# Spline tiles 6 to 18 in groups of four bases over 128x2048, with the next group's clamp between the second product and the last step

## The diff under test

Tiles 0 to 5 and tile 19 stay as they were. Tiles 6 to 18 take their bases in two groups of four, so clamps, squares, ramp, products and last steps work on 128x2048, with half as many instructions. The distances stay 512 wide; those of the second group go to a new place behind the other buffers. A clamp of one group is issued between the second product and the last step of the group before. In five tiles (7, 9, 12, 14, 16) the second group's clamp is a 2048-wide ramp on ScalarE; in the other eight both clamps are VectorE's. The outer loops over chunks are unrolled; the inner ones step by two tiles. The first lines of the cut diff are sizes and places, then ScalarE's part, then VectorE's.

```diff
+FIRST_WIDE = 6
...
+        da_wide = (x.rearrange("p (b n) -> p b n", n=CH),
+                   arena[:, WIDE:WIDE + 2 * GB * CH].rearrange("p (b n) -> p b n", n=CH))
...
+        def half(t, i):
+
+            return t[:, 2 * i:2 * i + 2].rearrange("p a b n -> p (a b) n")
...
+            def wide_ramp(n):
+
+                act.wait_ge(s_a3, NBAS * (n + 1))
+                act.wait_ge(s_d5, 2 * NG * n)
+                nc.scalar.activation(half(neg, 1), da_wide[1], ACT.Relu, bias=kn[:, 1:2], scale=-1.0)\
+                    .then_inc(s_wide1, 1)
+
+            def wide_squares(n, i, ramped=False):
+
+                act.wait_ge((s_wide0, s_wide1)[i], n - FIRST_WIDE + 1)
+                act.wait_ge(s_bas, NG * (n - 1) + 2 * (i + 1))
+                nc.scalar.activation(half(outer, i), half(neg, i), ACT.Square).then_inc(s_uv, 2)
+                nc.scalar.activation(half(inner, i), half(neg, i), ACT.Square, bias=kn[:, 7:8] if ramped else kn[:, 1:2],
+                                     scale=2.0).then_inc(s_uv, 2)
+
+            def wide_distances(n, src, i):
+                for k in range(2 * GB):
+                    knot = 2 * GB * i + k + 2
+                    nc.scalar.activation(da_wide[i][:, k, :], src, ACT.Abs, bias=neg_knots[:, knot:knot + 1]).then_inc(s_a3, 1)
+
+            def wide_job(n, src, before):
+
+                ring_free(n)
+                if before == "narrow":
+                    squares(n - 1, NG - 2)
+                    ramp(n - 1)
+                    squares(n - 1, NG - 1)
+                silu(n, src)
+                wide_distances(n, src, 0)
+                if before == "ramped":
+                    wide_ramp(n - 1)
+                if before != "narrow":
+                    wide_squares(n - 1, 1, before == "ramped")
+                wide_distances(n, src, 1)
+                wide_squares(n, 0)
+
...
+                    for c in range(2, NC):
+                        wide_job(hidden_tile(c), chunk(xn, c), "narrow" if c == 2 else "clamped")
+                        h_out(c - 1)
+                        n0 = output_tile(c - 1)
+                        act.wait_ge(s_h3, MT * c)
+                        with act.Fori(0, MT // 2) as k:
+                            wide_job(n0 + 2 * k, hidden_features(2 * k), "clamped")
+                            wide_job(n0 + 2 * k + 1, hidden_features(2 * k + 1), "ramped")
+                    h_out(NC - 1)
+                    n0 = output_tile(NC - 1)
+                    act.wait_ge(s_h3, MT * NC)
+                    wide_job(n0, hidden_features(0), "clamped")
+                    wide_job(n0 + 1, hidden_features(1), "ramped")
+                    wide_job(n0 + 2, hidden_features(2), "clamped")
+                    job_after_wide(n0 + 3, hidden_features(3))
...
+            def wide_clamped(n, i):
+                dve.wait_ge(s_a3, NBAS * n + 2 * GB * (i + 1))
+                nc.vector.tensor_scalar(half(neg, i), da_wide[i], kn[:, 1:2], kn[:, 1:2], ALU.min, ALU.subtract)\
+                    .then_inc((s_wide0, s_wide1)[i], 1)
+
+            def wide_basis(n, i, ramped=False, between=None):
+
+                at = NG * n + 2 * i
+                dve.wait_ge(s_uv, 2 * at + 2)
+                nc.vector.tensor_tensor(half(outer, i), half(outer, i), half(neg, i), ALU.mult).then_inc(s_d5, 2)
+                dve.wait_ge(s_uv, 2 * at + 4)
+                nc.vector.scalar_tensor_tensor(half(inner, i), half(neg, i), kn[:, 0:1], half(inner, i),
+                                               ALU.subtract if ramped else ALU.add, ALU.mult).then_inc(s_d5, 2)
+                if between is not None:
+                    between()
+                dve.wait_ge(s_d5, 2 * at + 4)
+                unused(n, 2 * (i + 1))
+                o = ring[:, bass.ds(n % RING, 1), 1 + 2 * i * GB:1 + 2 * (i + 1) * GB, :].rearrange("p o k n -> p (o k) n")
+                if ramped:
+                    nc.vector.scalar_tensor_tensor(o, half(inner, i), 0.0, half(outer, i), ALU.max, ALU.subtract, reverse1=True)\
+                        .then_inc(s_bas, 2)
+                else:
+                    nc.vector.scalar_tensor_tensor(o, half(inner, i), 0.0, half(outer, i), ALU.min, ALU.subtract)\
+                        .then_inc(s_bas, 2)
+
+            def wide_job(n, before, ramp=False):
+
+                if before == "narrow":
+                    for g in range(NG - CUBE_LAG, NG):
+                        cubes(n - 1, g)
+                        if g == NG - 1:
+                            wide_clamped(n, 0)
+                        splines(n - 1, g)
+                else:
+                    wide_basis(n - 1, 1, before == "ramped", lambda: wide_clamped(n, 0))
+                wide_basis(n, 0, between=None if ramp else lambda: wide_clamped(n, 1))
...
-                with dve.Fori(2, NC) as c:
-                    job(hidden_tile(c))
-                    h_jobs(c - 1, output_tile(c - 1))
+                for c in range(2, NC):
+                    wide_job(hidden_tile(c), "narrow" if c == 2 else "clamped")
+                    n0 = output_tile(c - 1)
+                    with dve.Fori(0, MT // 2) as k:
+                        wide_job(n0 + 2 * k, "clamped", ramp=True)
+                        wide_job(n0 + 2 * k + 1, "ramped")
                     add_out(c - 2)
-
-                job(output_tile(NC - 1))
-                job(output_tile(NC - 1) + 1)
+                n0 = output_tile(NC - 1)
+                wide_job(n0, "clamped", ramp=True)
+                wide_job(n0 + 1, "ramped")
                 add_out(NC - 2)
-                with dve.Fori(2, MT) as k:
-                    job(output_tile(NC - 1) + k)
+                wide_job(n0 + 2, "clamped")
+                job_after_wide(n0 + 3)
                 for g in range(NG - CUBE_LAG, NG):
                     cubes(TILES - 1, g)
```

More of the change, by code:

```diff
@@ L50 @@
 ARENA = 36864
+WIDE = RING * (NBAS + 1) * CH + MT * CH + 3 * NBAS * CH
 W_0, W_QKV, W_G1 = 0, P, 4 * P
@@ L213, in build @@
                   "l1_residual", "t2_ready"))
-        s_a3, s_rp, s_ramp, s_uv, s_d5, s_bas, s_th, s_silu, s_used, s_h0ps, s_h3, s_o3, s_gen = map(
-            sem, ("dist_ready", "clamped_ready", "ramp_ready", "squares_ready", "cubes_ready", "splines_ready",
+        s_a3, s_rp, s_ramp, s_wide0, s_wide1, s_uv, s_d5, s_bas, s_th, s_silu, s_used, s_h0ps, s_h3, s_o3, s_gen = map(
+            sem, ("dist_ready", "clamped_ready", "ramp_ready", "wide_clamped0", "wide_clamped1", "squares_ready", "cubes_ready", "splines_ready",
                   "features_ready", "silu_ready", "operands_used", "first_h_ps", "h_ready", "out_ready", "general_steps"))
@@ L240, in behind, with narrow_before @@
                 what(n - 1, g + NG - lag)
+        def narrow_before(n):
+            return n if n < FIRST_WIDE else FIRST_WIDE
+        def half(t, i):
+            return t[:, 2 * i:2 * i + 2].rearrange("p a b n -> p (a b) n")
         def chunk(t, c):
@@ L577, in squares @@
                 if g < NG - 1:
-                    act.wait_ge(s_rp, (NG - 1) * n + g + 1)
+                    act.wait_ge(s_rp, (NG - 1) * narrow_before(n) + g + 1)
                     knot_bias = kn[:, 1:2]
                 else:
-                    act.wait_ge(s_ramp, n + 1)
+                    act.wait_ge(s_ramp, narrow_before(n) + 1)
                     knot_bias = kn[:, 7:8]
@@ new lines, in job_after_wide @@
+            def job_after_wide(n, src):
+                ring_free(n)
+                silu(n, src)
+                for g in range(NG):
+                    if g == 0:
+                        for k in range(GB):
+                            nc.scalar.activation(da[:, 0, k, :], src, ACT.Abs, bias=neg_knots[:, k + 2:k + 3]).then_inc(s_a3, 1)
+                        wide_squares(n - 1, 1)
+                    else:
+                        if g >= SQUARE_LAG:
+                            squares(n, g - SQUARE_LAG)
+                        for k in range(GB):
+                            knot = GB * g + k + 2
+                            nc.scalar.activation(da[:, g % 2, k, :], src, ACT.Abs, bias=neg_knots[:, knot:knot + 1])\
+                                .then_inc(s_a3, 1)
@@ L677, in tiles @@
                 act.wait_ge(s_ln[1]["done"], NC)
-                with act.Fori(2, NC) as c:
-                    job(hidden_tile(c), chunk(xn, c))
-                    h_out(c - 1)
-                    h_jobs(c - 1, output_tile(c - 1))
-                h_out(NC - 1)
-                h_jobs(NC - 1, output_tile(NC - 1))
+                if job is general_job:
+                    with act.Fori(2, NC) as c:
+                        job(hidden_tile(c), chunk(xn, c))
+                        h_out(c - 1)
+                        h_jobs(c - 1, output_tile(c - 1))
+                    h_out(NC - 1)
+                    h_jobs(NC - 1, output_tile(NC - 1))
+                else:
+                    for c in range(2, NC):
```

(17 more changed lines are left out.)

## The program it belongs to

```python
def b_splines(x, grid, k):                 # 12 knots, k = 3: 8 bases
    x = x[..., None]
    bases = ((x >= grid[:-1]) & (x < grid[1:])).astype(x.dtype)
    for j in range(1, k + 1):
        left = (x - grid[:-(j + 1)]) / (grid[j:-1] - grid[:-(j + 1)])
        right = (grid[j + 1:] - x) / (grid[j + 1:] - grid[1:-j])
        bases = left * bases[..., :-1] + right * bases[..., 1:]
    return bases

def kan_layer(x, grid, w_base, w_spline):
    return jax.nn.silu(x) @ w_base.T + jnp.einsum('nig,oig->no', b_splines(x, grid, 3), w_spline)

h = kan_layer(xf, grid, w1_base, w1_spline)
out = kan_layer(h, grid, w2_base, w2_spline)
```

## Baseline

| | |
|---|---|
| time, median of 3 runs | 498.01 us (497.68 to 498.28) |
| profiled execution: its time / its span | 497.68 us / 495.9 us |
| busy: PE, DVE, ACT | 406.0 us (82%), 435.3 us (88%), 374.1 us (75%) |
| mean granted TensorE clock | 0.941 of full speed |
| chain that ended last: PE, DVE, ACT | 47%, 36%, 7% of the span |
| DVE product L1266, 128x1024, x80 | 1220 ns each |
| DVE second product L1268, 128x1024, x80 | 1290 ns each |
| DVE last step L1283 / L1285, 128x1024, x60 / x20 | 1222 / 1221 ns each |
| DVE clamp L1260, 128x1024, x60 | 809 ns each |
| ACT squares L586 / L587, 128x1024, x80 each | 1049 / 1133 ns each |
| ACT distance L613, 128x512, x160 | 707 ns each |
| ACT ramp L571, 128x1024, x20 | 1134 ns each |
| DVE addition L1309, 128x512, at 334.39 us | 0.69 us; the next starts 0.61 us after it |
| DVE last steps L1285 of the tiles, from 391.32 to 457.58 us | starts 16.2 to 17.0 us apart |

### Its profile

How to read it: one execution, slowest core, us unless ns; L and a number is a source line. 1 busy time by engine, 2 the same in 40 slices (tenths; PEclk the granted TensorE clock), 3 DMA queues, 4 the chain that set the end, 5 groups by cost and what they waited for, 6 DMA issues and landing times.

```text
span 495.9 us, 4020 instructions
## 1 busy us (share of the span) xinstructions
PE 406.0 (82%) x1036; PEld 188.7 (38%) x1036; DVE 435.3 (88%) x548; ACT 374.1 (75%) x535; POOL 36.1 (7%) x46
## 2 busy tenths in 40 slices
PE   3999978497995699799999999955999945565574
PEld 2334544365581444344444444421444411221221
DVE  4999979653336899999999999999999999999996
ACT  1572355436357989998899989988998899989980
POOL 9100013022311200000000000000000000000000
PEclk9999999799788599999999999998899999988979
DMA  8500000000000000000000000000000000000000
GB/s 314 227 0 2 0 0 0 2 0 1 0 0 1 1 0 1 0 0 1 0 1 0 0 1 0 0 0 21 0 0 0 0 0 22 1 0 21 0 1 22
DMA packets 3200, 7.93 MB, mean 16 GB/s; under 512 B 368, under 2 KB 2672, under 8 KB 2928
## 3 DMA queue, kind: packets, MB, share of 16 engines
q1 hardware_dynamic: 2608, 7.08, 3.7%
q10 hardware_dynamic: 576, 0.66, 0.5%
HBM read 6.69 MB, written 1.05 MB: 16 GB/s over the span
## 4 chain that ended last, share of the span: by engine, by line
PE 47%; DVE 36%; ACT 7%; issue 6%; DVEq 2%; DMA 1%; SPq 0%; ACTq 0%
PE ps L957 13%; PE ps L985 12%; DVE arena L1268 10%; DVE arena L1266 10%; DVE arena L1283 6%; PE ps L754 5%; PE ps L736 3%; DVE arena L1285 3%; PE ps L865 2%; PE ps L884 2%; ACT x L613 2%; DVE arena L1260 2%; PE ps L765 2%; DMA x<-in_x 1%; PE ps L317 1%
## 5 line engine op out<-in xcount | busy, mean ns | idle before, releaser
L985 PE MATMUL ps<-arena,w 128*128 128x512 f32 (+1 forms) x288 | 138.3, 628 | 46.9 <-DVE arena L1283 35.3
L985 PEld LDWEIGHTS ps<-arena,w 128*128 128x128 f32 x288 | 54.4, 197 | 130.3 <-issue 91.3
L1268 DVE SCALAR_TENSOR_TENSOR arena<-arena,kn 128x1024 f32<-128x1024 f32 x80 | 103.2, 1290 | 0.0
L586 ACT ACTIVATE arena<-arena 128x1024 f32<-128x1024 f32 x80 | 83.9, 1049 | 25.4 <-DVE arena L1260 23.5
L957 PE MATMUL ps<-arena,w 128*128 (+1 forms) x216 | 96.8, 610 | 5.7 <-ACT arena L656 3.2
L1266 DVE TENSOR_TENSOR arena<-arena 128x1024 f32<-128x1024 f32 x80 | 97.6, 1220 | 0.0
L587 ACT ACTIVATE arena<-arena,kn 128x1024 f32<-128x1024 f32 x80 | 90.7, 1133 | 0.0
L613 ACT ACTIVATE x<-arena,neg_knots 128x512 f32 (+1 forms) x128 | 84.4, 707 | 0.0
L1283 DVE SCALAR_TENSOR_TENSOR arena<-arena 128x1024 f32 (+1 forms) x60 | 73.3, 1222 | 3.2 <-DVE arena L1268 2.9
L957 PEld LDWEIGHTS ps<-arena,w 128*128 128x128 f32 x216 | 42.0, 195 | 60.2 <-issue 56.2
L1260 DVE TENSOR_SCALAR arena<-x,kn 128x1024 f32<-128x1024 f32 x60 | 48.6, 809 | 2.2 <-ACT x L613 2.2
(11 more groups left out here) (169 smaller groups left out, 367.2 us busy)
## 6 DMA issues: line engine op xcount, KB each, us to landing
w<-in_w SPq DMA_DIRECT2D x2, 2304.0 KB, 13.4
x<-in_x SPq DMA_DIRECT2D x4, 256.0 KB, 5.5
out<-t SPq DMA_DIRECT2D x4, 256.0 KB, 2.2
arena<-in_wa ACTq DMA_DIRECT2D x1, 288.0 KB, 5.4
arena<-in_wb SPq DMA_DIRECT2D x1, 256.0 KB, 6.3
consts<-in_consts ACTq DMA_DIRECT2D x1, 192.0 KB, 4.0
arena<-in_consts ACTq DMA_DIRECT2D x1, 136.0 KB, 6.6
vecs<-in_vecs ACTq DMA_DIRECT2D x1, 28.0 KB, 5.7
```

The costliest lines, as they stand in the source:

```text
L586: nc.scalar.activation(outer[:, g], neg[:, g], ACT.Square).then_inc(s_uv, 1)
L985: ins = nc.tensor.matmul(out_bank(c), w2[:, m, k, :], operand(n0 + m, k), start=(m == 0 and k == 0), stop=(m == MT - 1 and k == SLOTS - 1))
L1268: nc.vector.scalar_tensor_tensor(inner[:, g], neg[:, g], kn[:, 0:1], inner[:, g], ALU.add if g < NG - 1 else ALU.subtract, ALU.mult)\
```

## Expected

VectorE was taken to bound the kernel's second half. Eight clamped tiles saving 0.55 us and five ramped saving 0.65 made 7.7 us; less copies (three times 0.7) and switch (0.7), net 5: 493.0 us, range 490.0 to 497.0.

## Measured

The kernel needs nearly the same time, 0.43% more.

The changed kernel takes 499.82 us (499.50 to 500.45) where the kernel before takes 497.82 in the same runs: ratio 1.0043, 95% interval 1.0030 to 1.0056. It is slower by 2.0 us, or 0.4%; 493.0 had been forecast, faster by 5.

The account below looks back on a forecast made before the run.

Parts of the forecast that it names:

- VectorE sets the pace, so what it gains or waits goes into the span: Second half of the kernel: VectorE busy 39.73 of 40 us, so a microsecond off its stream is one off the span.
- Wide steps start 2.20, 2.26, 1.25 and 2.20 us apart, 7.9 us for four bases: VectorE's wide steps: 7.9 instead of 8.38 us for four bases; clamped tiles 15.8 instead of 16.37, 0.55 saved in each of eight.
- In a ramped tile ScalarE needs some 10 us from the clamp to the end of the ramped first square while VectorE has 9.1, so 15.7 us a tile: Five ramped tiles: VectorE needs only 14.8 us, but ScalarE's chain makes it 15.7 us, 0.65 us saved each.
- The forecast's 1.8 us for the wide first square: ScalarE's wide first square: about 1.8 us plus hand-overs, with only VectorE's last step of 2.2 us to hide behind.
- The copies of h delay three tiles by 0.7 us each: Copies of h delay the squares of three tiles by 0.7 us each, counted against the gain.
- The switch to wide groups costs 0.7: Going from narrow to wide groups costs about 0.7 us, counted against the gain.
- A thin margin of the first square could make it slower in every group: Strongest way to slower: first square misses by 0.4 us in each of 26 groups, ending near 503 us; slower's chance 0.14.
- a narrow tile had been put at 16.37 us: Today's tile, with one pair ramped on ScalarE, takes 16.37 us; the baseline for the wide tiles' savings.
- the forecast's own gain: Whole kernel: net 5 us faster, after 7.7 us saved in wide tiles less the copies' delays and the switch.

## Review

### Why the forecast was wrong

The main cause: in the five tiles whose second clamp is a ramp on ScalarE, VectorE waits 1.66 to 1.78 us for ScalarE's first square, 8.4 us in all, because ScalarE works in order and had the next tile's silu and four distances (3.0 us) queued ahead of the ramp. With only that order turned round, the ramp and its squares first, the same work took 491.21 us instead of 499.82, less than the 497.93 of the kernel before. With the ramps replaced by five more clamps on VectorE it took 495.63.

In the points below a half is the stretch from one 2,048-wide first product on VectorE to the next, that is, four bases; the thirteen wide tiles, 6 to 18, have 26 of them, and five lead over to a ramped group. Point by point:

- *VectorE sets the pace, so what it gains or waits goes into the span.* Held. The switch to wide groups took VectorE 0.9 us more, the stretch from the first product of tile 6 to that of tile 19 took 1.8 more, tile 19 took 0.2 less, and the span grew by 2.5. TensorE's longer gaps, with its mean clock at 0.921 instead of 0.941 of full speed, do not show in it: from tile 6 on VectorE's only long wait for TensorE is the one before the last addition, 2.08 us in both kernels.
- *Wide steps start 2.20, 2.26, 1.25 and 2.20 us apart, 7.9 us for four bases.* Held within 0.1: 7.98 us on the mean of the 21 halves that lead to no ramped group, against 8.38 for two narrow groups. That leaves 1.7 us less gained than forecast over all of them. The last step is followed after 2.20 us where the loops are unrolled and 2.28 inside loops, where the first square ends just as VectorE gets there. With the ramp first, the ramped square was done 1.3 us early, and there the last step was followed after 2.21 us inside the same loop. The Trainium skill (VectorE: DVE Perf Modes, "The TRN2 errata — SBUF-src ops pay a fixed extra latency per instruction") gives an fp32 two-tensor addition as (N+151)/0.96 ns, 2291 ns for 2,048 elements; the trace's 2291 ns for the product agrees. For 1,024 elements the formula makes an estimate of 1224 ns, and the trace has 1220.
- *In a ramped tile ScalarE needs some 10 us from the clamp to the end of the ramped first square while VectorE has 9.1, so 15.7 us a tile.* This is the step that failed. The mechanism was named and the size was off. In tile 12 of the changed kernel ScalarE's stretch, from the clamp's end at 360.13 to the first square's end at 371.05, is 10.9 us; VectorE's work there is 9.4, with a gap of 0.33 before the last step that a clamp otherwise fills. With 0.11 us from the square's end to the start of the product, the wait is 1.66 us where about 0.9 had been counted. The half takes 8.84 us, where 15.7 for the tile left it 7.8: five times 1.0 is 5.1 us of the miss.
- *Why ScalarE was sized too small.* Doubling the elements of a square took its duration from 1049 to 1909 ns and from 1133 to 1987, so 1,024 elements cost 0.86 us. The forecast's 1.8 us for the wide first square leaves them some 0.75, a rate that no row showed. The rows had the right one: 707 ns for a distance of 512 and 1133 for a square of 1,024 elements, both with a bias, are 0.43 us for 512. Over the four wide instructions of the stretch (two squares, the ramp, the first square) this is some 0.4 us of the 0.9. The forecast doesn't list its 10 us, so the rest can't be put to one term; the stretch also holds two gaps, 0.18 us after the clamp and 0.17 after the ramp. The Trainium skill (ScalarE: Activation LUTs, "What ACT_TABLE_LOAD costs") gives an instruction with a per-partition bias as about 280 ns and 0.833 ns an element, which makes an estimate of 1986 ns for 2,048; the trace agrees with 1987.
- *The copies of h delay three tiles by 0.7 us each.* 1.2, 1.1 and 0.2 us, 2.5 together instead of 2.1; the third falls under VectorE's addition of a finished output. In a kernel with the ramp first, issuing two of the three sets of copies in ScalarE's idle time gave back 1.6 us on VectorE's path, and 0.8 by the median times, 490.44 instead of 491.21.
- *The switch to wide groups costs 0.7.* 0.9, by the start of tile 6's first product.
- *A thin margin of the first square could make it slower in every group.* It was right at the margin, not over it: 0.1 us in a half inside loops, which is in the 7.98 above. The waits that turned the sign were in the five ramped tiles.

The terms that missed (5.1 ramped, 1.7 clamped halves, 0.4 copies, 0.2 switch) come to 7.4 us. Three small ones nearly cancel: a narrow tile had been put at 16.37 us and took 16.33 on the mean (214.12 us less 1.8 for three additions, over 13), so 0.5 us less could be gained; rounding had made the forecast's own gain 0.3 us smaller than its terms; and tile 19 took 0.2 us less from its first product to its last step. That is 7.4 us in all, the span having grown by 2.5 where the terms had said 4.9 less. By the medians the forecast missed by 6.8; the profiled execution of the changed kernel was 0.35 us above its median.

### What to carry to other kernels

When two engines hand work to and fro, moving a step off the busier one helps only if its chain through the other engine's in-order queue still fits under what is left to do: add up everything queued ahead of the step, with the rates that the rows show for two sizes of the same instruction. Merging instructions nearly doubles the merged pieces of that chain (a square from 1.05 to 1.91 us) while it saves only the small fixed parts, here 0.4 us per 8 us. Where the chain doesn't fit, look first at the queue's order: here putting the needed step ahead of work that nobody waits for yet was worth 8.6 us.

### What the runs showed of the hardware

- A wait was taken up later inside a loop: in the changed kernel, after the end of a wide clamp, ScalarE's square started 0.17 to 0.19 us later in the loops (360.13 to 360.31 in tile 12) and 0.08 to 0.09 us later in unrolled code, wherever it had been waiting for the clamp. What in the loop costs the 0.1 us, no run here separates. The second case, at tile 11:

```profile
341.75 1.34 DVE L1382 TENSOR_SCALAR arena<-x,kn 128x2048 f32<-128x2048 f32 x1
...
343.17 1.91 ACT L649 ACTIVATE arena<-arena 128x2048 f32<-128x2048 f32 x1 [2.27 <-issue]
```

- From 260 to 475 us TensorE's granted clock was 0.96 of full speed before and 0.92 after the change. In the changed kernel TensorE got its operands four bases at a time and stood idle up to 6.0 us at a stretch for VectorE, where it had been 2.8. The kernel with the ramp first had 0.92 too and took 491.21 us instead of 499.82.
